# First norm of a fused block: squares summed over channel blocks by accumulating f32 matmuls instead of VectorE reductions

## The chip, the cores and the metric

One Trainium2 chip, all 8 cores. Every core runs the same program on its own 2 of the 16 batches; the cores exchange nothing. The metric is the device time in microseconds of the slowest core.

## What is computed

The reference builds 128 tokens of 1,024 channels per batch from a state-space kernel, appends 32 text tokens, and puts the 160 tokens through attention and a routed feed-forward layer, each behind a layer norm. What the change touches is the first norm, ahead of attention (h has shape 16 x 160 x 1024):

```
def _layernorm(x, axis=-1, eps=1e-05):
    m = jnp.mean(x, axis=axis, keepdims=True)
    v = jnp.var(x, axis=axis, keepdims=True)
    return (x - m) / jnp.sqrt(v + eps)
...
    h = _L0_tok_ref(L0_tok_log_dt, x, L0_tok_B, L0_tok_inv_A_real, L0_tok_A_imag, 1024)
    h = jnp.concatenate([h, txt], axis=1)
    h = h + _L0_attn_ref(_layernorm(h, axis=-1), L0_attn_Wq, L0_attn_Wk, L0_attn_Wv, L0_attn_Wo)
    h = h + _L0_ffn_ref(_layernorm(h, axis=-1), ...)
```

## The kernel before, in words

Everything is held with channels on the 128 partitions: the 1,024 channels are KB = 8 blocks, and a tile such as `h2` is [128, 8, 320] for 8 blocks and 2 x 160 tokens. A mean over channels is therefore a sum over the 8 blocks, followed by a matmul with `avg`, a 128 x 128 f32 matrix of 1/1024, which sums over partitions and leaves the mean on every partition of a PSUM bank.

The program is written engine by engine: each engine has its own list of instructions in the order of the code, and semaphores connect them. No scheduler moves anything. A wait holds up all that stands behind it on its engine.

The norms are worked in parts. Parts 0 and 1 are the first norm: part 0 is the first 96 tokens of both batches (192 columns), part 1 is the last 32 tokens and the 32 text tokens of both (128 columns). Parts 2 and 3 are the second norm, one per batch (160 columns). For parts 0 and 1 the stations are:

- `token_sums` (L1278, VectorE) sums `h2` over blocks, `first_mean` (L523, TensorE) averages it;
- `centre` (L1363, VectorE) subtracts the mean into `xc` (it shows as `qs`, whose memory it uses), four blocks at a time;
- `squares` (L932, ScalarE) squares each half into `xsq`, which lies in the memory of `x1` and shows as `x`;
- `sums_of_squares` (L1357, VectorE) sums each half over its 4 blocks into `square_part` (shown as `prod`), and `variance` (L544, TensorE) multiplies the two sums with `avg`, accumulating into the bank var0 or var1;
- `root` (L936 and L938, ScalarE) takes (var + eps) to the power -1/2 by a logarithm and an exponential, `newton` (L1375 to L1379, VectorE) refines it, and `normalise` (L1384, VectorE) multiplies `xc` by it;
- `high_x` (L946, ScalarE) writes the high f16 half of the result to `x1[:, 0]`, `low_x` (L1389, VectorE) the low half to `x1[:, 1]`. Since `x1` lies over `xsq`, `high_x(0)` first waits until all squares were read (`square_sum` at 4);
- `qk_product(4)` (L535 to L537, TensorE) starts the projections when `x_ready` is at 3.

The order around this place, by engine, is

```
TensorE:  first_mean(0), turned(6), turned(7), first_mean(1), variance(0), variance(1), qk_product(4), ...
VectorE:  centre(0), token_sums(3), mean_used(0), centre(1), sums_of_squares(0), mean_used(1),
          sums_of_squares(1), newton(0), normalise(0, xc), newton(1), normalise(1, xc), low_x(0), low_x(1), ...
ScalarE:  tokens(6), squares(0, [0]), tokens(7), squares(0, [1]), squares(1), root(0), root(1), high_x(0), high_x(1), ...
```

`turned` (L446) transposes the last state-space results, also as f32 matmuls, and `kernels` (L428) forms them.

Of the kernel before, what the change touches and what calls it, by code (L numbers as in the profile page):

```python
# [26 lines left out]
DIM, T, KB = 1024, 320, 8  # L27
# [36 lines left out]
def fusion_kernel(nc, D, out_d):  # L64
    with ExitStack() as ctx, ExitStack() as early, ExitStack() as late:
# [3 lines left out]
        def sem(name):  # L69
            return ctx.enter_context(nc.semaphore(name))  # L70
# [11 lines left out]
        ident, avg = sb("ident", [P, P]), sb("avg", [P, P])  # L82
# [10 lines left out]
        square_part = [prod[:, 2 + h, :] for h in range(2)]  # L93
# [50 lines left out]
        xsq = x1[:, :, :, :].rearrange("p a k t -> p (a k t)").bitcast(F32).rearrange("p (k t) -> p k t", k=KB)  # L144
# [20 lines left out]
        xsq2 = kvflat[:, KB * T:KB * T + KB * TB].rearrange("p (k t) -> p k t", k=KB)  # L165
# [34 lines left out]
        sum_ready, square_sum, part_sum, centred, squared, log_ready, root_ready, norm_ready, hi_made, x_ready = (  # L200
            sem(n) for n in ("sum_ready", "square_sum", "part_sum", "centred", "squared", "log_ready", "root_ready", "norm_ready", "hi_made", "x_ready"))
# [11 lines left out]
        def batches(m, cols):  # L213

            names = "p (b t) -> p b t" if len(m.shape) == 2 else "p k (b t) -> p k b t"
            m = m.rearrange(names, b=CH)
            return m[:, :, cols] if len(m.shape) == 3 else m[:, :, :, cols]
# [7 lines left out]
        def columns(n, m):  # L225


            if n < 2:
                return batches(m, (slice(0, GH * (GROUPS - 1)), slice(GH * (GROUPS - 1), TB))[n])
            return m[:, CB[n - 2]] if len(m.shape) == 2 else m[:, :, CB[n - 2]]  # L230

        def count_of(n):
            return GH * (GROUPS - 1) if n == 0 else TB - GH * (GROUPS - 1)

        def bank_columns(n, ps):
            return ps[:, 0:CH * count_of(n)].rearrange("p (b t) -> p b t", b=CH) if n < 2 else ps[:, 0:TB]
# [20 lines left out]
        def full(eng, name):  # L257

            ps, written, _, n = place(name)
            eng.wait_ge(written, n + 1)  # L260
            return ps
# [106 lines left out]
        def _(pe):  # L368
            mm = nc.tensor.matmul
# [5 lines left out]
            for gr in range(GROUPS):  # L375
                rows = slice(GH * gr, GH * gr + GH)
                for t in range(3):
                    last = mm(psum[0:96, gr, 0:128], select[rows, t, :], terms[rows, t, :, :].rearrange("p a n -> p (a n)"),
                              start=(t == 0), stop=(t == 2))
# [99 lines left out]
            for n in range(4):  # L479
                last = transpose(ms[:, 128 * n:128 * n + 128], xf[:, n // 2, n % 2, :, :].rearrange("p a m -> p (a m)"), ident[:, :])  # L480
# [29 lines left out]
            def bank(name):  # L510
                ps, written, freed, n = place(name)
                if n >= 1:
                    pe.wait_ge(freed, n)
                elif name in LATE:

                    pe.wait_ge(sa_free[LATE.index(name)], last_scores(LATE.index(name)))
                return ps, written
# [13 lines left out]
            def split_product(out, w_hi, w_lo, x, ready=None):  # L531
# [5 lines left out]
                    last = mm(out, w_lo(k), x[:, 0, k, :], start=False, stop=(k == KB - 1))  # L537
                return last

            def variance(n):  # L540
                ps, f = bank(f"var{n}")
                for h in range(2):
                    pe.wait_ge(square_sum, 2 * n + h + 1)
                    last = mm(bank_columns(n, ps), avg[:, :], columns(n, square_part[h]), start=(h == 0), stop=(h == 1))  # L544
                last.then_inc(f, 1)

# [113 lines left out]
                last.then_inc(f, 1)  # L660


            variance(0)
            variance(1)
            qk_product(4)
            for j in range(4):
                qk_product(j)
# [161 lines left out]
        def _(act):  # L829
# [95 lines left out]
            def squares(n, halves=(0, 1)):  # L925
                dst = columns(n, xsq) if n < 2 else xsq2
                if n == 3:

                    act.wait_ge(square_sum, 6)
                for h in halves:  # L930
                    act.wait_ge(centred, 2 * n + h + 1)
                    A(dst[:, HALVES[h]], columns(n, xc)[:, HALVES[h]], ACT.Square).then_inc(squared, 1)  # L932
# [7 lines left out]
            def high_x(n):  # L940
                if n == 0:

                    act.wait_ge(square_sum, 4)
                for h, k in enumerate(HALVES):
                    act.wait_ge(norm_ready, 2 * n + h + 1)
                    A(columns(n, x1[:, 0])[:, k], columns(n, xc)[:, k], ACT.Copy).then_inc(hi_made, 1)  # L946
# [93 lines left out]
            for b in range(CH):  # L1040
# [5 lines left out]
                ps = full(act, f"routT{b}")  # L1046
# [5 lines left out]
                for n, third in enumerate(THIRDS):  # L1052
                    ps = full(act, f"os{b}{n}")
# [140 lines left out]
        def _(dve):  # L1194
            v = nc.vector
# [155 lines left out]

            def sums_of_squares(n):

                src = columns(n, xsq) if n < 2 else xsq2
                for h, k in enumerate(HALVES):
                    dve.wait_ge(squared, 2 * n + h + 1)
                    v.tensor_reduce(columns(n, square_part[h]), src[:, k].rearrange("p k b t -> p b t k" if n < 2 else "p k t -> p t k"),  # L1357
                                    AX.X, ALU.add).then_inc(square_sum, 1)

            def centre(n):  # L1360
# [32 lines left out]
            token_sums(3)  # L1393
            mean_used(0)
            centre(1)
            sums_of_squares(0)
            mean_used(1)
            sums_of_squares(1)
            newton(0)
            normalise(0, xc)  # L1400
            newton(1)
# [173 lines left out]
            ps = full(dve, "first")  # L1575
# [142 lines left out]
```

## Time and profile before

| | us |
|---|---|
| median of 3 runs | 264.7 (264.5 to 264.71) |
| the profiled execution's own time | 263.5 |
| its span, slowest core (core 3) | 261.5 |
| spans of the eight cores | 257.4 to 261.5 |
| busy in that span: TensorE / VectorE / ScalarE / GpSimd | 193.8 / 184.4 / 114.9 / 81.4 |

A span runs from a core's first to its last instruction; 2.0 us of the execution's own time lie outside it. Rows of the timeline give the start in us from the start of the span, the time until the last instruction of the row ends, the engine, the line, the operation with its operands, and in brackets how long the engine had been idle and what released it. An f32 matmul shows as two weight loads (engine PEld) and two matmul records: it goes through the array in two passes. The granted clock (PEclk) is the share of TensorE's 2.4 GHz: 0.50 is 1.2 GHz, 1.00 is 2.4 GHz, and a value between them says that the level changed inside the stretch.

### The profile page before, as it was taken

To read this page: it belongs to the slowest core of one execution; us is meant where nothing else is said; L and a number is where in the kernel's file an instruction comes from. 1 tells how busy PE (TensorE), PEld (TensorE's weight loads), DVE (VectorE), ACT (ScalarE), POOL (GpSimd) and SP (SyncE) were. 2 spreads that over 40 slices of the span, in tenths; PEclk is the share of its full clock that TensorE was granted. 3 is DMA by queue.
4 is the path that set the end of the run, shared out by engine and by line. 5 is a ranking of instruction groups with operands and counts; after the bars stand their busy time and mean duration, and the time that the engine had idled before them with its cause. 6 is when DMAs were issued, how large, how long until landed. Compare 5 with 4: busy or idle time off the path is not lost.

```text
span 261.5 us, 5475 instructions; the slowest of 8 cores (257.4 to 261.5 us)
## 1 busy us (share of the span) xinstructions
PE 193.8 (74%) x2310; PEld 141.6 (54%) x2310; DVE 184.4 (71%) x304; ACT 114.9 (44%) x149; POOL 81.4 (31%) x94
## 2 busy tenths in 40 slices
PE   0188766466752349999991899975997999798795
PEld 0021653254641227777781885442467978786594
DVE  3873999938678996873174069789455886887974
ACT  1278745246763484111110069754852871151400
POOL 0588484365503000886440000011341121030100
PEclk9995795757895559999999599999799999999999
DMA  6989900000000000039999100000296000000022
GB/s 137 298 223 316 295 6 3 0 3 0 6 3 0 0 0 3 0 87 207 231 236 235 29 4 2 2 3 2 93 351 232 4 0 3 4 0 25 28 79 75
DMA packets 13374, 21.04 MB, mean 80 GB/s; under 512 B 3595, under 2 KB 12430, under 8 KB 12558
## 3 DMA queue, kind: packets, MB, share of 16 engines
q1 hardware_dynamic: 13350, 20.70, 29.8%
q8 instruction: 18, 0.29, 0.5%
q14 instruction: 6, 0.05, 0.1%
HBM read 16.88 MB, written 1.31 MB: 70 GB/s over the span
## 4 chain that ended last, share of the span: by engine, by line
DVE 33%; PE 31%; issue 13%; DMA 8%; ACT 7%; POOL 4%; SPq 2%; DVEq 0%; POOLq 0%
DMA raw<-in_wo 4%; PE psum L535 4%; PE psum L536 4%; PE psum L537 3%; DMA qs<-in_we 3%; DVE prod L1357 2%; PE psum L456 2%; PE psum L779 2%; PE psum L428 2%; PE psum L778 2%; DVE g L1272 2%; DVE wo L1468 2%; PE psum L408 2%; DVE mxa L1427 2%; DVE gt L1273 2%
## 5 line engine op out<-in xcount | busy, mean ns | idle before, releaser
L535 PE MATMUL psum<-x,wqk 128*128 128x320 f16 x80 | 24.6, 307 | 7.5 <-DVE x L1389 7.5
L536 PE MATMUL psum<-x,wqk 128*128 128x320 f16 x80 | 24.6, 308 | 0.0
L537 PE MATMUL psum<-x,wqk 128*128 128x320 f16 x80 | 24.5, 307 | 0.0
L723 PE MATMUL psum<-x,wo 128*128 128x160 f16 x104 | 21.8, 233 | 1.5 <-DVE h L1576 1.5
L725 PE MATMUL psum<-x,wo 128*128 128x160 f16 x104 | 21.8, 233 | 0.0
L724 PE MATMUL psum<-x,wo 128*128 128x160 f16 x104 | 21.8, 233 | 0.0
L1158 POOL TENSOR_TENSOR x<-att,x 128x512 f16<-128x512 f32 (+1 forms) x4 | 5.5, 1366 | 50.8 <-ACT x L1001 50.8
L778 PE MATMUL psum<-x,wqk 128*128 128x160 f16 x128 | 18.4, 233 | 0.0
L779 PE MATMUL psum<-x,wqk 128*128 128x160 f16 x128 | 18.4, 233 | 0.0
L968 ACT ACTIVATE rt<-att 128x640 f16<-128x640 f32 x5 | 3.7, 737 | 31.1 <-POOL att L1150 20.9
L1149 POOL TENSOR_TENSOR att<-prod 128x320 f32<-128x320 f32 x5 | 8.4, 1679 | 27.8 <-DVE prod L1416 27.8
L1126 POOL TENSOR_TENSOR wo<-lw,wo 128x1024 f32<-128x1024 f32 x5 | 13.9, 2778 | 7.8 <-ACT lw L866 7.8
L987 ACT ACTIVATE rawkv<-psum,fac 128x512 f32<-128x512 f32 x24 | 14.7, 690 | 1.1 <-PE psum L624 0.6
L980 ACT ACTIVATE wo<-raw,scale 128x2048 f16<-128x2048 f32 x4 | 7.8, 1998 | 15.4 <-DVE dq L1301 15.4
L456 PE MATMUL psum<-raw 128*128 128x128 bf16 x128 | 9.7, 248 | 6.4 <-DMA raw<-in_wo 6.4
L535 PEld LDWEIGHTS psum<-x,wqk 128*128 128x128 f16 x80 | 8.0, 101 | 11.1 <-issue 7.8
L446 PE MATMUL psum<-ident,xf 128*64 128x64 f32 x128 | 6.2, 251 | 9.6 <-ACT h L879 4.9
L456 PEld LDWEIGHTS psum<-raw 128*128 128x128 bf16 x128 | 9.5, 113 | 6.8 <-DMA raw<-in_wo 6.5
L778 PEld LDWEIGHTS psum<-x,wqk 128*128 128x128 f16 x128 | 12.5, 98 | 0.6 <-issue 0.5
L779 PEld LDWEIGHTS psum<-x,wqk 128*128 128x128 f16 x128 | 12.5, 98 | 0.1
L428 PE MATMUL psum<-wo,g 128*32 128x64 f32 x256 | 11.7, 282 | 0.4 <-issue 0.4
L1427 DVE TENSOR_REDUCE mxa<-psum 128x4 f32<-128x512 f32 x16 | 10.3, 682 | 2.1 <-PE psum L588 1.9
(265 smaller groups left out, 608.4 us busy)
## 6 DMA issues: line engine op xcount, KB each, us to landing
raw<-in_wq SPq DMA_DIRECT2D x1, 4096.0 KB, 18.5
raw<-in_wo SPq DMA_DIRECT2D x4, 1024.0 KB, 10.3
raw<-in_wf SPq DMA_DIRECT2D x1, 4096.0 KB, 17.6
qs<-rt SPq DMA_DIRECT2D x24, 80.0 KB, 6.5
out<-h SPq DMA_DIRECT2D x8, 160.0 KB, 1.9
rawkv<-in_wk SPq DMA_DIRECT2D x1, 1024.0 KB, 9.6
rawkv<-in_wv SPq DMA_DIRECT2D x1, 1024.0 KB, 11.7
grid<-in_grid SPq DMA_DIRECT2D x1, 840.0 KB
```

The costliest lines, as they stand in the source:

```text
L428: last = mm(by_steps[q % 2][r:r + 32, h // 4, :], part[:, gr % 2, LH * (q % 2) + h, :, :].rearrange("p i c -> p (i c)"), ampL[:, LH * q + ...
L456: last = mm(grams[n], block_, block_, start=(i == 0), stop=(i == len(todo) - 1))
L535: mm(out, w_hi(k), x[:, 0, k, :], start=(k == 0), stop=False)
L536: mm(out, w_hi(k), x[:, 1, k, :], start=False, stop=False)
L537: last = mm(out, w_lo(k), x[:, 0, k, :], start=False, stop=(k == KB - 1))
L723: mm(ps[:, 0:TB], wo[:, 0, k, c], x[:, 0, k, :], start=(k == 0), stop=False)
L724: mm(ps[:, 0:TB], wo[:, 0, k, c], x[:, 1, k, :], start=False, stop=False)
L725: last = mm(ps[:, 0:TB], wo[:, 1, k, c], x[:, 0, k, :], start=False, stop=(k == KB - 1))
L778: mm(ps[:, 0:TB], wf[:, k, c], x2[:, 0, k, CB[b]], start=(k == 0), stop=False)
L779: last = mm(ps[:, 0:TB], wf[:, k, c], x2[:, 1, k, CB[b]], start=False, stop=(k == KB - 1))
L987: A(pf[:, 4 * (n % 2) + g, :], ps, ACT.Exp, scale=fac[:, 0:1]).then_inc(score_free(f"S{n}{g}"), 1)
L1427: v.tensor_reduce(mxa[:, b, kv, :], ps.rearrange("p (h k) -> p h k", h=4), AX.X, ALU.max).then_inc(score_free(f"M{kv}{b}"), 1)
```

## The change

For parts 0 and 1 TensorE now reads the squares themselves: 8 accumulating f32 matmuls with `avg`, one per channel block, in place of 2 matmuls over sums that VectorE had made. VectorE's four reductions of the first norm go. The second norm keeps its reductions; its semaphore values shift because the first norm no longer counts on `square_sum`. `high_x(0)` now waits for the bank var1 to be full, since TensorE is the last reader of the squares.

```
+            def first_variance(n):
+
+                ps, f = bank(f"var{n}")
+                for k in range(KB):
+                    if k % 4 == 0:
+                        pe.wait_ge(squared, 2 * n + k // 4 + 1)
+                    last = mm(bank_columns(n, ps), avg[:, :], columns(n, xsq)[:, k], start=(k == 0), stop=(k == KB - 1))
+                last.then_inc(f, 1)
+
             def variance(n):
                 ps, f = bank(f"var{n}")
                 for h in range(2):
-                    pe.wait_ge(square_sum, 2 * n + h + 1)
+                    pe.wait_ge(square_sum, 2 * (n - 2) + h + 1)
...
-            variance(0)
-            variance(1)
+            first_variance(0)
+            first_variance(1)
...
                 if n == 3:
 
-                    act.wait_ge(square_sum, 6)
+                    act.wait_ge(square_sum, 2)
...
             def high_x(n):
                 if n == 0:
 
-                    act.wait_ge(square_sum, 4)
+                    full(act, "var1")
...
             centre(1)
-            sums_of_squares(0)
             mean_used(1)
-            sums_of_squares(1)
             newton(0)
```

In TensorE's list between the last `first_mean` (L523) and the first projection (L535), with `psum<-prod` the product over VectorE's sums and `psum<-x` the product over the squares:

```order
 L523 MATMUL psum<-sums,avg 128x128 [waits sum_ready]
-L544 MATMUL psum<-prod,avg 128x192 [waits square_sum] x2
-L544 MATMUL psum<-prod,avg 128x128 [waits square_sum] x2
+L546 MATMUL psum<-x,avg 128x192 [waits squared]
+L546 MATMUL psum<-x,avg 128x192 x3
+L546 MATMUL psum<-x,avg 128x192 [waits squared]
+L546 MATMUL psum<-x,avg 128x192 x3
+L546 MATMUL psum<-x,avg 128x128 [waits squared]
+L546 MATMUL psum<-x,avg 128x128 x3
+L546 MATMUL psum<-x,avg 128x128 [waits squared]
+L546 MATMUL psum<-x,avg 128x128 x3
 L535 MATMUL psum<-x,wqk 128x320 [waits x_ready,pj_free0,lo_k]
```

Four matmuls that each waited for VectorE become sixteen that wait for ScalarE once per four.

In VectorE's list from the second `centre` (`qs<-h,psum`) to the first `newton`, before:

```order
L1363 TENSOR_TENSOR qs<-h,psum 128x8x64 [waits centred,pj_full1]
L1363 TENSOR_TENSOR qs<-h,psum 128x8x64
L1357 TENSOR_REDUCE prod<-x 128x2x96 [waits squared] x2
L1357 TENSOR_REDUCE prod<-x 128x2x64 [waits centred,squared]
L1357 TENSOR_REDUCE prod<-x 128x2x64 [waits squared]
L1375 TENSOR_TENSOR prod<-prod 128x2x96 [waits root_ready,pj_full2]
L1376 SCALAR_TENSOR_TENSOR prod<-psum,prod 128x2x96 [waits dve_chain]
```

and with the change, where the lines are eight or nine higher:

```order
L1371 TENSOR_TENSOR qs<-h,psum 128x8x64 [waits centred,pj_full1]
L1371 TENSOR_TENSOR qs<-h,psum 128x8x64
L1383 TENSOR_TENSOR prod<-prod 128x2x96 [waits centred,root_ready,pj_full2]
L1384 SCALAR_TENSOR_TENSOR prod<-psum,prod 128x2x96 [waits dve_chain]
L1386 TENSOR_SCALAR prod<-prod 128x2x96 [waits pj_free2]
```

The first `newton` now stands right behind the second `centre`; the instructions behind it keep their order.

## Rows read from the trace of the kernel before

**Rows 1.** Spans and granted clock of all cores.

```profile
core 1: 261.3 us, clock 0.895
...
core 3: 261.5 us, clock 0.883
core 4: 257.4 us, clock 0.881
```

**Rows 2.** Chain of waits that ended last, core 3: start us, us, what.

```profile
80.14 0.81 PE psum L523 x2
...
83.55 1.46 DVE prod L1357
85.01 0.04 issue
85.06 1.02 PE psum L544 x2
...
86.10 0.43 ACT prod L936
...
87.02 0.37 DVE prod L1375
...
92.76 2.35 DVE x L1389 x3
95.11 0.14 issue
95.25 0.43 PE psum L535
```

**Rows 3.** Timeline of VectorE and ScalarE, core 3.

```profile
82.17 4.70 DVE L1357 TENSOR_REDUCE prod<-x 128x192 f32<-128x768 f32 x4
...
88.50 1.83 DVE L1384 TENSOR_TENSOR qs<-qs,prod 128x768 f32<-128x768 f32 x2
...
78.91 0.83 ACT L932 ACTIVATE x<-qs 128x768 f32<-128x768 f32 x1
81.69 1.23 ACT L932 ACTIVATE x<-qs 128x512 f32<-128x512 f32 x2 [1.95 <-DVE qs L1363]
...
89.55 1.65 ACT L946 ACTIVATE x<-qs 128x768 f16<-128x768 f32 x2 [1.07 <-DVE qs L1384]
```

**Rows 4.** Timeline of TensorE, core 3, at half clock and at full clock.

```profile
80.14 0.80 PE L523 MATMUL psum<-sums,avg 128*128 128x128 f32 x2 [2.13 <-DVE sums L1278]
83.69 1.00 PE L544 MATMUL psum<-prod,avg 128*128 128x192 f32 x2 [2.76 <-DVE prod L1357]
...
210.84 0.51 PE L732 MATMUL psum<-sums,avg 128*128 128x160 f32 x2 [0.20 <-POOL sums L1180]
211.19 0.44 PE L734 MATMUL psum<-h,avg 128*128 128x160 f32 x2
```

**Rows 5.** Timeline of TensorE, core 3, the longest run of f32 matmuls.

```profile
213.21 2.34 PE L741 MATMUL psum<-qs,wg 128*8 128x160 f32 x16
```

**Rows 6.** Windows, core 3: us, busy by engine (x count), PEclk, DMA share, GB/s.

```profile
62.00:64.00 2.00, 0.08 (x1) 0.00 (x0) 1.85 (x3) 1.89 (x3) 1.58 (x1) 1.00 0.00 0
64.00:66.00 2.00, 1.50 (x35) 1.41 (x39) 0.39 (x1) 0.70 (x3) 1.84 (x1) 0.53 0.03 8
66.00:68.00 2.00, 2.00 (x100) 2.00 (x96) 1.93 (x2) 0.49 (x3) 0.52 (x1) 0.62 0.00 0
68.00:70.00 2.00, 1.57 (x88) 1.37 (x79) 2.00 (x3) 1.98 (x2) 1.04 (x1) 1.00 0.02 4
```

**Rows 7.** Timeline of TensorE, core 3, in the same stretch.

```profile
64.50 1.12 PE L446 MATMUL psum<-ident,xf 128*64 128x64 f32 x16 [2.42 <-ACT h L879]
65.55 0.44 PE L428 MATMUL psum<-wo,g 128*32 128x64 f32 x8
```

**Rows 8.** Windows around the first projections, cores 1, 3 and 4 in turn.

```profile
94.00:96.00 2.00, 0.52 (x3) 0.32 (x4) 2.00 (x4) 2.00 (x2) 0.00 (x0) 0.50 0.00 0
...
100.00:102.00 2.00, 2.00 (x13) 1.32 (x12) 0.93 (x3) 1.22 (x1) 0.00 (x0) 0.80 0.03 8
...
80.00:88.00 8.00, 4.33 (x10) 2.50 (x10) 6.90 (x10) 2.24 (x5) 1.42 (x2) 0.50 0.00 0
...
98.00:100.00 2.00, 2.00 (x16) 1.38 (x15) 2.00 (x1) 2.00 (x2) 0.00 (x0) 0.94 0.03 8
...
92.00:94.00 2.00, 1.12 (x5) 0.68 (x6) 2.00 (x4) 2.00 (x2) 0.00 (x0) 0.50 0.00 0
...
98.00:100.00 2.00, 2.00 (x14) 1.31 (x13) 0.85 (x2) 0.62 (x1) 0.00 (x0) 0.84 0.00 0
```

More of the change, by code:

```diff
@@ L1352, in sums_of_squares @@
             def sums_of_squares(n):
-                src = columns(n, xsq) if n < 2 else xsq2
                 for h, k in enumerate(HALVES):
                     dve.wait_ge(squared, 2 * n + h + 1)
-                    v.tensor_reduce(columns(n, square_part[h]), src[:, k].rearrange("p k b t -> p b t k" if n < 2 else "p k t -> p t k"),
+                    v.tensor_reduce(columns(n, square_part[h]), xsq2[:, k].rearrange("p k t -> p t k"),
                                     AX.X, ALU.add).then_inc(square_sum, 1)
```

## The prediction

> **What bounds the kernel now.** I read the cores first [rows 1]. The spans run from 257.4 to 261.5 us, and the slowest two, cores 3 and 1, are 0.2 us apart, so a gain on one core alone would be worth little; it has to come on all of them, and it can, since they run the same program. Next I read the chain that ended last on core 3 [rows 2]. In the first norm it runs from the second mean on TensorE (80.14) to a reduction on VectorE that ends at 85.01, to the second product with the averaging matrix (85.06 to 86.08), to ScalarE's logarithm at 86.10, to the refinement on VectorE at 87.02, and on to the first projection at 95.25. So the four reductions lie on the path: 4.70 us of VectorE [rows 3], of which the first two, for part 0, decide when var0 is full, and the two for part 1 end at 86.87, just ahead of the refinement (82.17 plus 4.70). Nothing else ends later there. Behind 95.25 TensorE works through the projections, and later stages follow from them, so I count what is gained at 95.25 as gained at the end.
>
> The third thing to see is the clock. From 80 to 88 us core 3 was granted 0.50, the lower level, 1.2 GHz [rows 8]. The price of any matmul added in this stretch is the price at half clock, unless the added work itself brings the clock up.
>
> **The change, part by part.** *Removed:* four reductions, 4.70 us of VectorE. VectorE has nothing to put in their place: the next instruction in its list is the refinement of part 0, which needs var0 through ScalarE. By themselves they give nothing; what counts is when var0 is full. *Removed:* four matmuls over the sums, replaced below.
>
> *Added for part 0:* 8 matmuls of 192 columns, 16 passes. Price of a pass: the longest unbroken run of f32 matmuls, 16 records of 160 columns at full clock, took 2.34 us [rows 5]. A matmul outlasts its pass by a tail: the pair that began at 211.19 took 0.44 [rows 4], two passes and a tail, so 14 further passes took 1.90: 0.136 us a pass, and a tail of 0.17. For 192 columns that is 0.163 at full clock and 0.326 at half. A single matmul at half clock agrees: 1.00 us [rows 4] is 0.65 for two passes, and 0.35 for the first weight load and the tail, some 0.15 and 0.2. So the part takes 16 x 0.326 = 5.2 us at half clock, 2.6 at full. It cannot start before TensorE is through with the second mean (80.14 plus 0.80, of which the last 0.2 is tail in which the next pass already runs), so at 80.75 or so. The squares it needs are there: ScalarE ended the second half of part 0 at 79.74 and began part 1 at 81.69, done at 82.92 [rows 3]. At half clock var0 is full at 80.75 + 5.2 + 0.2 = 86.15, against 86.08 before. **At half clock the exchange is nil**: TensorE takes as long for the squares as VectorE and TensorE together took.
>
> *Does the clock stay at half?* Here I use what the clock did elsewhere. On core 3 the f32 matmuls of the state-space stage began at 64.50 after 2.4 us of idling, ran nearly unbroken, and the clock, 0.53 in the stretch 64 to 66 and 0.62 in 66 to 68, is 1.00 from 68 [rows 6, 7]. A share of 0.62 over 2 us is 0.48 us at full, so it rose at 67.5, 3.0 us after the work began; it was all f32 work. At the projections core 3 began at 95.25 and has 0.94 in 98 to 100, which puts the rise at 98.2, 3.0 us later. Core 1 began at 95.48 (0.52 us busy in 94 to 96) and has 0.80 in 100 to 102: 100.8, 5.3 us later. Core 4 began at 92.88 and rose at 98.6, 5.8 us later [rows 8]. So under unbroken work the rise came 3.0 to 5.8 us after the start. In the changed kernel unbroken work starts with the second mean at 80.14 and lasts until part 1 is done, so the rise falls between 83.1 and 85.9. Every microsecond of half-clock work behind it takes half as long: the passes would end at 85.95 at half clock, so a rise at 83.1 saves 1.4 us, at 85.9 nothing, at the middle, 84.5, **0.7 us**. I take the middle, since the three delays at the projections spread over the whole interval.
>
> *Added for part 1:* 8 matmuls of 128 columns, 16 passes of 0.109 at full clock, 0.217 at half: 1.7 or 3.5 us behind part 0. At full clock var1 is full some 1.9 us behind var0, near 87.3; had the clock stayed at half it would be 86.0 + 3.5 + 0.2 = 89.65. The refinement of part 1 stands behind the normalisation of part 0, which ended at 90.33 (88.50 plus 1.83) [rows 3], and ScalarE needs some 0.8 us before it (0.43 for the logarithm [rows 2] and near as much for the exponential). So part 1 is covered at full clock by over 1 us, and even at half clock it lands within 0.15 us of its time. *The new wait:* high_x(0) now waits for var1 full. Queued behind it on ScalarE are high_x(1) and the conversions of the weights. But root(1), just ahead of it, already waits for var1, so nothing is delayed that was not delayed before; at half clock it would start near 90.5 instead of 89.55 and end, 1.65 us on [rows 3], at 92.1, and its taker, low_x(0), starts only at 92.76 [rows 2]. Nothing. *Shifted semaphore values of the second norm:* the same order, nothing. *What is late next:* with var0 earlier, the chain var0, ScalarE, VectorE stays what it is and moves as a whole.
>
> *Sum against the profiled execution:* span 261.5 less 0.7 = 260.8, own time 263.5 less 0.7 = 262.8. The median of the runs, 264.7, stands 1.2 above the profiled execution; the same 0.7 off it gives **264.0 us**.
>
> **The rivals.** *A: the clock does not rise in time.* The passes begin after TensorE had idled for 2.1 us and had only one mean [rows 4], and the interval of delays ends where part 0 ends. For it: the four products of before left the clock at 0.50 up to 88. Against: they had gaps, in which they waited for the sums; 4.33 us of those 8 were busy, the mean included [rows 8]. Then var0 keeps its time, part 1 costs up to 0.15: 264.7 to 264.9. Chance 0.17.
>
> *B, slower: the weight loads are not hidden.* The same 128 x 128 f32 matrix is loaded again for every pass. If a load of 0.15 us stood ahead of each pass at half clock, a pass would take 0.48, and 16 of them 7.6: with the rise at 84.5, 8 passes before it and 8 at 0.26 behind it, var0 comes at 86.7, 0.6 us late; without a rise, 2.3 us late. Middle: 1.3, 266.0 us. It decides from a pass of about 0.40 us on, at which 84.5 is no longer early enough. Against it: two f32 products with this very matrix followed each other at 210.84 and 211.19 [rows 4], four passes from 210.84 to 211.63; four passes of 0.136, one load and one tail make 0.8, four loads would make 1.1. That was at full clock. Chance 0.09. The Trainium skill's page TensorE: Matmul & The Clock Gate, section Weight-path perf modes, says that the fast weight load is on only where the weights are not FP32, which speaks against many small f32 products; the rows say that the slower load still fits behind a pass. By that rule with no overlap the sum would be rival B's.
>
> *C: the whole gain of the removed reductions.* If TensorE ran at full clock from the start, part 0 would take 2.6 us, var0 would be full at 83.5, 2.6 us earlier: 262.1 us. Against it: the clock is at 0.50 throughout 80 to 88 on core 3, and the slowest core sets the time. Chance 0.05. The Trainium skill's page VectorE: DVE Perf Modes, section Rules for kernel authors, calls `tensor_reduce` on a hot path the slowest VectorE operation and says to restructure; that is right of the 4.70 us [rows 3], but by it alone the gain would be C's, and the rows put TensorE's own time in the way.
>
> *D: half is given back at the projections.* If their clock rises at the same moment as before although they start 0.7 us earlier, the time gained is spent at half clock and only 0.35 is left: 264.35. For it: the delays there differ from core to core by 2.8 us with no cause in the order of the work. Against: it can as well come sooner. Chance 0.13.
>
> **How the numbers follow.** My forecast (0.4 to 1.4 us gained, middle 0.7) has 0.56, A 0.17, D 0.13, B 0.09, C 0.05. A measurement of this kernel can tell about 0.2%, 0.53 us, from no change. Faster by more: nine tenths of the forecast and C, 0.55. Within: the rest of the forecast, A and D, 0.36. Slower: B, 0.09. The range runs from 262.9 (a gain of 1.4, and 0.4 more if the projections' clock comes up sooner) to 265.1 (A's 264.9 and the 0.2 by which the runs shown differ). It leaves out B and C and a little of the tails, some 0.17.
>
> **What would show it.** In the new profile: 32 f32 records of the squares in one unbroken run behind the second mean; records of 192 columns spaced by 0.33 us until the granted clock goes to 1.00 between 83 and 86, then by 0.16; no VectorE reduction there; the logarithm of part 0 at some 85.4 instead of 86.10; root(1) well ahead of the refinement of part 1; the first projection near 94.5. A clock of 0.50 until 88 would mean A, a spacing of 0.48 would mean B, a spacing of 0.16 from the first pass C, a first projection earlier by 0.7 at an unchanged end D. If the logarithm came earlier by over 2 us, or the projections started later than before, I would be wrong in the price of a pass.

## The result and the profile after

The changed kernel took **270.17 us** (median of 5 runs, 269.33 to 272.87) against 264.7 us for the kernel before in the same session: a ratio of **1.0261 [1.0207, 1.0316]**. The profiled execution is the median one, 270.17 us. A run is called disturbed below when one pair of cores has a mean clock under 0.845 (such pairs lie at 0.77 to 0.84, the others at 0.88 to 0.95): all five runs of the changed kernel are, so this ratio sets disturbed runs against undisturbed ones and does not price the work of the change by itself. The cores are read first again.

```profile
core 0: 267.8 us, clock 0.825
core 1: 266.5 us, clock 0.805
core 2: 255.9 us, clock 0.927
core 3: 258.9 us, clock 0.900
core 4: 268.0 us, clock 0.825
core 5: 268.2 us, clock 0.825
core 6: 267.6 us, clock 0.818
core 7: 266.6 us, clock 0.818
```

The picture is split. Six cores, the pairs 0 and 1, 4 and 5, 6 and 7, are slower than any core before; cores 2 and 3 are faster (core 3 was 261.5 in [rows 1]). Something costs six cores some 10 us and spares two that run the same program. So the profile is read twice: the spared cores for what the change does, the others for what was lost.

**The spared core 3.** The chain of waits that ended last, from 79 us on (start us, us, what), which answers to [rows 2]:

```profile
79.60 0.80 PE psum L523 x2
80.40 4.50 PE psum L546 x16
...
84.92 0.43 ACT prod L945
...
85.84 0.37 DVE prod L1383
...
91.58 2.35 DVE x L1397 x3
93.94 0.14 issue
94.07 0.42 PE psum L535
```

The reductions are gone, and the squares on TensorE (L546) stand in their place. From the second mean to ScalarE's logarithm it is 84.92 - 79.60 = 5.32 us, where it was 86.10 - 80.14 = 5.96 [rows 2]; to the first projection 14.47 where it was 15.11. Both are 0.64 shorter. That the projection came 1.18 us earlier on the clock is for the other half no work of the change: the mean itself came 0.54 earlier. On the other seven cores the stretch from mean to logarithm is 4.69 to 4.81 us, against 5.79 to 5.97 before, so the gain there is about 1.2.

Core 3's timeline shows the burst (the unbroken f32 matmuls of the squares), the two instructions between which part 1 is covered, and `high_x(0)` with its new wait:

```profile
80.19 6.47 PE L546 MATMUL psum<-x,avg 128*128 128x192 f32 x32
...
86.70 0.37 ACT L945 ACTIVATE prod<-psum,eps 128x128 f32<-128x128 f32 x1 [0.97 <-PE psum L546]
...
88.37 1.65 ACT L955 ACTIVATE x<-qs 128x768 f16<-128x768 f32 x2 [0.95 <-DVE qs L1392]
...
89.06 0.28 DVE L1383 TENSOR_TENSOR prod<-prod 128x128 f32<-128x128 f32 x1
```

The 32 records are one unbroken run. Part 1's logarithm starts at 86.70 and its taker at 89.06. `high_x(0)` starts at 88.37, and what released it is VectorE's normalisation (L1392), not the bank var1. Windows of TensorE on the same core (stretch: us, busy (x count), granted clock, DMA share, GB/s):

```profile
80.00:84.00 4.00, 4.00 (x14) 0.50 0.00 0
84.00:88.00 4.00, 2.67 (x21) 0.99 0.00 0
...
96.00:100.00 4.00, 4.00 (x25) 0.78 0.00 0
```

The clock was at its lower level to 84, and 0.99 over 84 to 88 puts the rise at 84.08: 4.5 us behind the mean. On the other seven cores the same windows put it 3.2 to 3.8 us behind theirs.

**A disturbed core.** Windows of TensorE on core 0:

```profile
98.00:100.00 2.00, 2.00 (x17) 1.00 0.00 0
100.00:102.00 2.00, 2.00 (x15) 0.88 0.00 0
102.00:110.00 8.00, 8.00 (x51) 0.81 0.00 0
110.00:140.00 30.00, 30.00 (x205) 0.81 0.83 206
...
180.00:190.00 10.00, 8.20 (x65) 0.71 0.30 105
...
260.00:262.00 2.00, 2.00 (x28) 0.81 0.18 60
262.00:264.00 2.00, 2.00 (x30) 0.94 0.07 22
```

And core 2 in the same execution, with all engines' busy times ahead of the clock (PE, PEld, DVE, ACT, POOL):

```profile
102.00:110.00 8.00, 8.00 (x61) 5.76 (x60) 7.18 (x8) 0.74 (x1) 6.44 (x3) 1.00 0.00 0
110.00:140.00 30.00, 26.69 (x228) 20.25 (x226) 14.72 (x29) 3.54 (x5) 15.02 (x13) 1.00 0.91 216
```

Core 0 has the full clock from 98 to 100. It is granted 0.88 in 100 to 102 and 0.81 from then on, to 262 and a bit (0.94 in 262 to 264 is two thirds of a stretch at 1.00), but for 3.4 us at 0.50 from 182.4 on, which the 0.71 of 180 to 190 holds. 0.81 is neither of the two levels, it lies between them. Here a value between the levels does not say, as was assumed ahead of the prediction, that the level changed inside the stretch: it stands unchanged over 110 to 140. In 102 to 110 both cores are busy throughout, and core 0 gets through 51 matmuls where core 2 gets through 61. All six slow cores (0, 1 and 4 to 7) go down between 100.6 and 101.4 us and come up between 262.6 and 263.3. The projections' cadence says the same. Core 0's timeline, then core 2's:

```profile
120.15 0.34 PE L536 MATMUL psum<-x,wqk 128*128 128x320 f16 x1
120.32 0.34 PE L537 MATMUL psum<-x,wqk 128*128 128x320 f16 x1
```

```profile
120.01 0.30 PE L536 MATMUL psum<-x,wqk 128*128 128x320 f16 x1
120.14 0.30 PE L537 MATMUL psum<-x,wqk 128*128 128x320 f16 x1
```

From 102.3 to 109.5 us core 0 starts 44 of them in 7.21 us, one every 0.164, and core 2 starts 53 in 7.20, one every 0.136: 0.83 of the pace. The gaps are even, 0.163 to 0.166 on core 0 and 0.135 to 0.136 on core 2, so this is one steady pace and no mix of the two levels. Had TensorE bounded all of the 158 us at 0.81, 158 x 0.19 = 30 us would be lost; core 0 ends 11.9 us behind core 2, so in the rest of the time other engines or transfers were what it waited for.

So the local step worked, and a clock that the profile before never shows took the time back several times over. In the other four runs of the changed kernel it struck other pairs: 2 and 3 with 6 and 7 in the second, 0 and 1 alone in the third. One pair is enough, as the slowest core sets the time.

### The profile page after: what moved, and what is told of

The parts are those of the page before. It is cut to its first block, busy times and chain, and to the rows that moved or that the text cites. A ratio compares the mean times of both kernels' runs of the same rounds, so it can differ in the third digit from the quotient of the medians.

```text
span 268.2 us, 5519 instructions; the slowest of 8 cores (255.9 to 268.2 us)
## 1 busy us (share of the span) xinstructions
PE 217.4 (81%) x2334; PEld 158.8 (59%) x2334; DVE 182.8 (68%) x300; ACT 115.3 (43%) x149; POOL 83.0 (31%) x94
## 4 chain that ended last, share of the span: by engine, by line
PE 57%; DVE 28%; ACT 6%; issue 5%; DMA 1%; POOL 1%; DVEq 0%
PE psum L535 5%; PE psum L536 5%; PE psum L537 5%; PE psum L732 3%; PE psum L734 3%; PE psum L733 3%; PE psum L788 3%; PE psum L787 3%; PE psum L428 3%; PE psum L408 2%; DVE wo L1474 2%; DVE g L1281 2%; DVE gt L1282 2%; PE psum L572 2%; PE psum L573 2%
## 5 line engine op out<-in xcount | busy, mean ns | idle before, releaser
L535 PE MATMUL psum<-x,wqk 128*128 128x320 f16 x80 | 27.1, 339 | 7.4 <-DVE x L1397 7.4
L536 PE MATMUL psum<-x,wqk 128*128 128x320 f16 x80 | 27.2, 340 | 0.0
L537 PE MATMUL psum<-x,wqk 128*128 128x320 f16 x80 | 27.1, 339 | 0.0
L732 PE MATMUL psum<-x,wo 128*128 128x160 f16 x104 | 25.7, 256 | 0.7 <-DVE h L1582 0.7
L734 PE MATMUL psum<-x,wo 128*128 128x160 f16 x104 | 25.7, 256 | 0.0
L733 PE MATMUL psum<-x,wo 128*128 128x160 f16 x104 | 25.7, 256 | 0.0
L787 PE MATMUL psum<-x,wqk 128*128 128x160 f16 x128 | 21.4, 254 | 0.0
L788 PE MATMUL psum<-x,wqk 128*128 128x160 f16 x128 | 21.4, 254 | 0.0
L535 PEld LDWEIGHTS psum<-x,wqk 128*128 128x128 f16 x80 | 8.7, 109 | 12.0 <-issue 7.6
L787 PEld LDWEIGHTS psum<-x,wqk 128*128 128x128 f16 x128 | 13.7, 108 | 0.7 <-issue 0.7
L788 PEld LDWEIGHTS psum<-x,wqk 128*128 128x128 f16 x128 | 13.8, 108 | 0.1
L428 PE MATMUL psum<-wo,gt 128*32 128x64 f32 x256 | 11.2, 270 | 1.4 <-issue 1.4
L732 PEld LDWEIGHTS psum<-x,wo 128*128 128x128 f16 x104 | 11.4, 110 | 1.0 <-DVE h L1582 0.9
L446 PEld LDWEIGHTS psum<-ident,xf 128*64 128x64 f32 x128 | 5.5, 169 | 10.7 <-issue 10.3
```

Source lines behind the costliest of these rows:

```text
L428: last = mm(by_steps[q % 2][r:r + 32, h // 4, :], part[:, gr % 2, LH * (q % 2) + h, :, :].rearrange("p i c -> p (i c)"), ampL[:, LH * q + ...
L446: last = mm(by_channels[q][64 * odd:64 * odd + 64, 64 * n:64 * n + 64].rearrange("p (h n) -> p h n", h=4), steps[:, n, :], pick, start=Tru ...
L535: mm(out, w_hi(k), x[:, 0, k, :], start=(k == 0), stop=False)
L536: mm(out, w_hi(k), x[:, 1, k, :], start=False, stop=False)
L732: mm(ps[:, 0:TB], wo[:, 0, k, c], x[:, 0, k, :], start=(k == 0), stop=False)
L733: mm(ps[:, 0:TB], wo[:, 0, k, c], x[:, 1, k, :], start=False, stop=False)
```

## The experiments

Three theories. *Chip* ("chance" in the recorded expectations): a granted 0.81 comes and goes with the chip, and the five runs were bad luck. *Burst*: the 32 f32 matmuls ahead of the projections bring it on by themselves. *Onset*: it depends on how TensorE comes to the projections, that is on how early they start and at which clock. The expectations call it "early clock" and later split it: "early step" blames a rise soon behind their start, "two steps" a rise that follows the one in the squares by some 13.6 us. Four chips were used, chip 2 in two sessions and the others in one each, so a chip and its hour can't be told apart. The medians are of all runs; a ratio is of comparable runs against the kernel before on the same chip, with its 95% interval, and is missing where there were too few.

| kernel | chip | disturbed | median us | ratio |
|---|---|---|---|---|
| before | 1 / 2 / 2 / 3 / 4 | 5 of 23 / 1 of 24 / 0 of 23 / 1 of 17 / 0 of 23 | 265.4 / 263.79 / 263.55 / 264.59 / 264.25 | |
| changed, again | 1 | 6 of 7 | 269.6 | |
| changed, again_2 | 3 | 4 of 7 | 268.58 | |
| changed, again_3 | 2 | 0 of 12 | 263.13 | 0.9963 [0.9927, 0.9999] |
| changed, again_4 | 4 | 0 of 12 | 263.24 | 0.9955 [0.9929, 0.9981] |
| burst_alone | 1 | 4 of 12 | 265.36 | 0.997 [0.9922, 1.0018] |
| run_ahead | 2 | 0 of 12 | 263.15 | 0.9978 [0.9951, 1.0005] |
| run_ahead_2 | 3 | 1 of 12 | 263.76 | 0.9983 [0.9948, 1.0018] |
| late_projections | 2 | 0 of 12 | 265.28 | 1.0042 [1.0013, 1.007] |
| late_projections_2 | 3 | 0 of 6 | 266.87 | 1.0114 [1.0057, 1.0171] |
| late_projections_3 | 4 | 0 of 12 | 266.28 | 1.0053 [1.0029, 1.0077] |
| later_3_6 | 2 | 1 of 6 | 267.65 | 1.0131 [1.008, 1.0182] |
| part0_only | 2 | 0 of 12 | 262.91 | 0.9944 [0.9908, 0.9979] |
| filler | 1 | 0 of 8 | 262.67 | 0.9917 [0.9882, 0.9952] |
| clock_held | 2 | 0 of 7 | 261.07 | 0.99 [0.9865, 0.9936] |
| clock_held_2 | 3 | 0 of 6 | 260.58 | 0.986 [0.9817, 0.9904] |
| bf16_squares | 1 | 0 of 11 | 261.83 | 0.9887 [0.9855, 0.9918] |
| bf16_held | 2 | 0 of 6 | 258.93 | 0.9807 [0.9768, 0.9845] |
| bf16_held_2 | 2 | 1 of 6 | 258.65 | 0.9787 [0.9742, 0.9831] |

### The changed kernel again, unedited

> The changed kernel once more, unedited. What stands to be told apart: in its first profile the cores 2 and 3 ended 2.2 to 2.6 us earlier than before (255.9 and 258.9 against 258.1 and 261.5 us), while the other six held a granted clock of 0.81 from about 101 to 262 us and ended at 266.5 to 268.2. Chance (the chip happened to be in that state): most runs near 262.5 us, no core at 0.81. Burst (the unbroken f32 matmuls of the squares bring the lower level on) and early clock (the projections' clock now comes up about 3.0 to 3.7 us after their start on every core, before it took up to 5.8 on five of eight): 269 to 273 us in nearly every run, some pair of cores at 0.81, the untouched cores at 254 to 260.

> The changed kernel unedited, as the control for the three beside it: the last four runs were on another chip than the four before, and there the kernel before itself showed 0.81 in 1 run of 24, against 5 of 23. If 0.81 belongs to the change on any chip: in most runs, 269 to 271 us. If it belongs to the chip and the change together: rare where the kernel before shows it rarely, and then about 262.5 us, 1.5 to 2 us under the kernel before.

> The changed kernel unedited, as the control on the chip of this call: 0.81 on some cores in half of the runs or more, those at 268 to 272 us, the others at 263 to 264.

> The changed kernel unedited, as the control of its neighbour. On a chip of the first kind 0.81 in half of the runs or more, 268 to 272 us; on one of the second kind in none, 262 to 264 us. Both kinds have been seen; the kernel before shows which it is only weakly (5 of 23 and 1 of 17 against 1 of 47).

On chips 1 and 3, 10 of 14 runs were disturbed, with 6 of 40 for the kernel before beside them; on chips 2 and 4 none of 24 were, with 1 of 70. With the five runs of the result the changed kernel has 15 of 43, the kernel before 7 of 115 (of its five in the result's session only the times are on record, 264.42 to 265.76, and they are counted as undisturbed). Both halves count. How often 0.81 appears goes with the chip, so the chip theory has its share, though no chip is simply free of it: chip 2 shows it in 3 runs of other kernels of the table. And where it is frequent, the changed kernel meets it far more often, so it isn't luck alone: over all four chips it is 10 of 38 against 7 of 110, which has a chance of 0.002 if the two kernels were alike and the runs independent. Where it stays away, the change is slightly faster, by 0.37% and 0.45%, some 1.0 and 1.2 us; both intervals end just below 1. The four undisturbed runs on chips 1 and 3 agree in sign but for one: 262.92, and 263.08, 263.64 and 266.13, where the undisturbed runs of the kernel before have medians of 265.04 and 264.54.

### The burst alone

To the kernel before, the same 16 f32 matmuls are added, into a bank that nobody reads; the reductions stay.

```
+            def burst(n):
+                for k in range(KB):
+                    if k % 4 == 0:
+                        pe.wait_ge(squared, 2 * n + k // 4 + 1)
+                    mm(bank_columns(n, sa[0]), avg[:, :], columns(n, xsq)[:, k], start=(k == 0), stop=(k == KB - 1))
...
+            burst(0)
             variance(0)
+            burst(1)
             variance(1)
...
                     act.wait_ge(square_sum, 4)
+                    full(act, "var1")
```

> The kernel before, with the sixteen f32 matmuls of the squares added into a bank that nobody reads; the reductions stay, and the variance still comes from them, so the first projection starts near 95.2 us as before. The added result is not used. Burst: some cores at 0.81 from about 100 us on, 268 to 272 us. Early clock: the projections start when they did, their clock comes up at scattered times, no core at 0.81, 264.5 to 265.5 us. Chance: 264.5 to 265.5 us.

Core 3's timeline of TensorE:

```profile
79.68 3.98 PE L545 MATMUL psum<-x,avg 128*128 128x192 f32 x16
83.50 1.15 PE L551 MATMUL psum<-prod,avg 128*128 128x192 f32 x4
84.48 1.95 PE L545 MATMUL psum<-x,avg 128*128 128x128 f32 x16
86.27 0.61 PE L551 MATMUL psum<-prod,avg 128*128 128x128 f32 x4
94.04 0.43 PE L535 MATMUL psum<-x,wqk 128*128 128x320 f16 x1 [7.16 <-DVE x L1399]
```

The burst is there, without a gap, and so is the early rise in the squares; only the path still goes through the reductions. On the same chip and beside the same runs of the kernel before, 4 of 12 were disturbed against 5 of 23, and 6 of 7 for the changed kernel. So the burst by itself does not bring the rate of the changed kernel (a gap as wide as that between 6 of 7 and 4 of 12 has a chance of 0.04 if the two are alike); whether it raises the rate a little, so few runs can't tell. It costs no time that can be told either (0.997 [0.9922, 1.0018]): TensorE waits there anyway, and what counts is when var0 is full.

### The start of the projections

*run_ahead*: the kernel before, with a filler of five f32 matmuls of 128 columns with `avg`, into a bank that nobody reads, placed just ahead of the first projection, so that the clock comes up sooner there. *late_projections*: the changed kernel, with two additions of VectorE (unused) ahead of the low half of x, so that the projections start later though the burst is unchanged.

```
             variance(1)
+            pe.wait_ge(norm_ready, 4)
+            filler(5)
             qk_product(4)
```

```
             normalise(1, xc)
+            for _ in range(2):
+                link(v.tensor_tensor(prod[:, 2:4, :], h2[:, 0:2, :], h2[:, 2:4, :], ALU.add))
             low_x(0)
```

> The kernel before with 5 f32 matmuls of 128 columns between the last normalisation (92.8 us) and the first projection (95.2 us), into a bank that nobody reads; no squares on TensorE. Unbroken work then starts 2.4 us earlier, so the projections' clock should come up 0.5 to 3.8 us after their start in place of 3.0 to 5.8, worth 1.2 us on a core. Early step: 0.81 in most runs, 267 to 271 us. Two steps and burst: 0.81 as rare as in the kernel before, the others at 263 to 264.5 us.

> The kernel before with 5 f32 matmuls just ahead of the projections, beside the control. Early step: 0.81 as often as in the control, clearly more often than in the kernel before. Two steps and burst: as rare as in the kernel before, and then 0.5 us or so under it.

> The changed kernel with two further VectorE additions (640 columns, about 0.73 us each, their result is not used) between the last normalisation and the low halves, so that the projections start about 1.4 us later, near 95.5 us, and the squares are as in the change. Where things stand: 0.81 showed on some pair of cores in 11 of 12 runs of the changed kernel, 5 of 23 of the kernel before, 4 of 12 with the squares' matmuls added to it, none of 8 with the filler and none of 11 with bf16 squares. Three theories are left. Early step: it comes when the projections' clock goes from half to full within 3.0 to 4.6 us of their start on both cores of a pair, while VectorE and ScalarE still convert weights. Two steps: it comes when the clock was up in the norm, was given up, and comes up again some 13.6 us after it first did. Burst: the unbroken f32 squares at full clock set it off by themselves, and it shows later. Early step: the clock now comes up 5 to 7 us after the start, 0.81 in 1 run of 5 or fewer, the rest at 264.5 to 266 us. Two steps and burst: 0.81 in most runs, 269 to 273 us.

> The changed kernel with the projections 1.4 us later, beside its control. Early step: 0.81 clearly rarer than in the control, the rest near the kernel before or 1 us above it. Two steps and burst: as often as in the control.

> The changed kernel with the projections 1.4 us later, beside its control. If the time of the rise counts: 0.81 clearly rarer than in the control, where the control shows it, and 265 to 267 us. If only the chip counts: as often as in the control. If the control shows none, nothing follows.

With run_ahead the clock rises 1.4 to 3.1 us behind the first projection in its two profiles, as early as in the changed kernel or earlier, and 1 of 24 runs was disturbed, on chip 3 this 1 of 12 beside 4 of 7 for the changed kernel (a chance of 0.04 if the two were alike): an early rise at the projections doesn't seem to be enough. The late projections keep the burst, and on chip 3 none of 6 was disturbed, with 4 of 7 beside it for the changed kernel, a chance of 0.05 if the two were alike. Together with clock_held_2 (below), which keeps the burst as well, it is 0 of 12 against 4 of 7; if the three were alike, all four would fall among those 7 with a chance of (7·6·5·4)/(19·18·17·16) = 0.009, though these two kernels were put together after their results were known. So it looks as if what follows the burst matters, which speaks for the onset theory; but late projections are no cure, they cost 0.4 to 1.1%. The chain of core 4, the slowest, in late_projections:

```profile
91.89 0.75 DVE prod L1410
...
92.66 0.83 DVE prod L1410
...
96.10 0.42 PE psum L535
```

and its windows:

```profile
96.00:100.00 4.00, 3.90 (x15) 0.50 0.02 4
100.00:102.00 2.00, 2.00 (x13) 0.78 0.00 0
```

The two additions cost 1.6 us, and the rise now comes at 100.9, 4.8 us behind the start: the delay is paid once on the path and again at half clock.

*later_3_6* has five of these additions in place of two, to shift the start further; *part0_only* sums the squares of part 0 on TensorE and those of part 1 on VectorE as before.

```
-            first_variance(1)
+            variance(1)
...
             mean_used(1)
+            sums_of_squares(1)
             newton(0)
```

> The changed kernel with five VectorE additions ahead of the low halves in place of two, whose result is not used: the projections start 3.6 us later than in the change, near 97.7 us. By the rows of the other runs their clock should then come up 2.9 to 3.8 us after they start, as in the change, but 17.07 us after it came up in the squares, in place of 13.65. If the delay after the start counts: 0.81 as often as in the control. If the interval between the two rises counts: as rare as in the kernel before. Without 0.81 the time is 263.5 + 3.6 = 267 us.

> Half of the change: part 0 through TensorE's squares, part 1 through VectorE's reductions as before. The f32 run is 3.3 us of half-clock work shorter, var0 comes as early, the projections start as in the change. If the amount of f32 work at full clock counts: 0.81 rarer than in the control. If only the two rises count: as often. Without 0.81: 263 to 264 us.

Neither settles the trigger. The later start gave two cases in one kernel: the rise came 2.7 to 2.9 us behind the start on four cores and 5.5 to 5.6 on the other four, and one run of 6 was disturbed on a chip where the changed kernel had none of 12. part0_only had none, but then neither had its control. Its time says something else: 0.9944 [0.9908, 0.9979] beside 0.9963 [0.9927, 0.9999] for the whole change, so the gain comes from part 0 and part 1 adds nothing that can be measured.

### Holding the clock up

*filler*: the kernel before with 16 such matmuls behind the second product, to bridge the wait until the projections. *clock_held*: the changed kernel with 6, 6 and 5 of them, in three places.

```
             variance(1)
+            filler(16)
             qk_product(4)
```

```
             first_variance(1)
+            filler(6)
+            pe.wait_ge(norm_ready, 2)
+            filler(6)
+            pe.wait_ge(norm_ready, 4)
+            filler(5)
             qk_product(4)
```

> The kernel before, with 16 f32 matmuls of 128 columns put behind the last variance product, where TensorE idles from 87.7 to 95.2 us, into a bank that nobody reads. They end by 94.8 at half clock, so the first projection starts when it did, but the clock should be up when it starts, which by the rows of before is worth 1.5 us (3.0 us at half clock) to 2.9 us (5.8 us) on each core: 262.3 us if nothing else happens. Early clock: TensorE at full clock together with VectorE and ScalarE on all cores brings 0.81 on some cores, 267 to 271 us. Burst: here too f32 matmuls run unbroken, so 0.81 as well, though later than the burst of the change. Neither right: no core at 0.81, about 262.3 us.

> The changed kernel with 17 f32 matmuls of 128 columns in three groups (6 behind the squares, 6 behind the normalisation of part 0, 5 behind that of part 1), into a bank that nobody reads, so that the clock that the squares brought up is still up when the projections start near 94 us. Early step and two steps: no core at 0.81, since the clock comes up only once and before the projections; 1.2 us from the earlier start and 1.5 us or more from the clock, 261.5 to 262.3 us. Burst: the squares are as in the change, so 0.81 in most runs, 266 to 270 us.

> The changed kernel with the clock held up to the projections, beside its control. Early step and two steps: no 0.81, about 2.7 us under the kernel before (261.07 against 263.79 us in the last runs). Burst: 0.81 as often as in the control.

Timeline of TensorE on core 3 with the filler, then its windows:

```profile
87.92 5.09 PE L543 MATMUL psum<-h,avg 128*128 128x128 f32 x32
95.65 0.30 PE L535 MATMUL psum<-x,wqk 128*128 128x320 f16 x1 [2.64 <-DVE x L1395]
```

```profile
88.00:92.00 4.00, 4.00 (x26) 0.66 0.00 0
92.00:96.00 4.00, 1.36 (x13) 1.00 0.00 0
```

The work that nobody needs brings the clock up at 90.7; it is still up at 95.65, 2.6 us after the filler ended, and the first projection takes 0.30 us instead of 0.43 [rows 2]. This alone, on the kernel before, gains 0.83%, more than the change does on its good chips. clock_held gains 1.0 and 1.4%, with no disturbed run of 13. But it holds the clock through the start of the projections on only four cores in one profile and five in the other. Core 3 in the first, timeline and window:

```profile
92.47 0.42 PE L535 MATMUL psum<-x,wqk 128*128 128x320 f16 x1 [1.05 <-DVE x L1407]
```

```profile
92.00:96.00 4.00, 3.53 (x14) 0.57 0.00 0
```

Here the clock is back at its lower level when the projections start (0.42, and 0.57 over the stretch), although TensorE worked until 91.4.

### The squares in bf16

The squares and a copy of the averaging matrix are kept in bf16, so each square is rounded more coarsely than in the change; bf16_held adds fillers of 10, 6 and 5.

```
-        xsq = x1[:, :, :, :].rearrange("p a k t -> p (a k t)").bitcast(F32).rearrange("p (k t) -> p k t", k=KB)
+        xsq = x1[:, 1, :, :].bitcast(BF16)
+        avgb = x1[:, 0, 0, 0:P].bitcast(BF16)
...
-                    last = mm(bank_columns(n, ps), avg[:, :], columns(n, xsq)[:, k], start=(k == 0), stop=(k == KB - 1))
+                    last = mm(bank_columns(n, ps), avgb, columns(n, xsq)[:, k], start=(k == 0), stop=(k == KB - 1))
...
             channels(3)
+            v.tensor_copy(avgb, avg[:, :])
```

> The changed kernel with the squares written as bf16 and multiplied with a bf16 copy of the averaging matrix: one pass a block in place of two slower ones, 8 x 0.16 us at half clock for part 0 in place of 8 x 0.65. So var0 is full near 82.2 us in place of 84.7, the run of matmuls is 2.2 us long and ends before the clock can come up, and the first projection starts some 2.6 us earlier than in the changed kernel, near 91.5 us. Burst: the long f32 run is gone, no core at 0.81, 261 to 262 us. Early clock: the projections again start behind an idle stretch, their clock comes up 3.0 to 5.8 us later at scattered times as before, no core at 0.81, 261 to 262 us. If cores show 0.81 here, neither of the two is the cause, but the earlier start itself.

> The kernel with bf16 squares and, behind them, 21 f32 matmuls of 128 columns in three groups (10, 6 and 5, placed as in the run above), so that the clock is up when the projections start near 91.6 us. No theory expects 0.81. The clock at the start of the projections is worth 1.5 to 2.5 us on the 261.8 us of bf16 squares alone: 259.5 to 260.5 us. Should 0.81 show here, holding the clock is no cure and the count of the filler alone was luck.

> The bf16 squares with the clock held up to the projections, once more on the chip of this call: no 0.81, 4.5 to 5.5 us under the kernel before (258.9 against 263.8 us in the last run), whatever the control shows.

Timeline of TensorE on core 3, bf16_held:

```profile
79.63 1.49 PE L547 MATMUL psum<-x 128*128 128x192 bf16 x8
81.28 1.20 PE L547 MATMUL psum<-x 128*128 128x128 bf16 x8 [0.16 <-ACT x L952]
82.28 5.39 PE L553 MATMUL psum<-h,avg 128*128 128x128 f32 x32
88.43 1.38 PE L553 MATMUL psum<-h,avg 128*128 128x128 f32 x10 [0.76 <-DVE qs L1404]
90.86 0.30 PE L536 MATMUL psum<-x,wqk 128*128 128x320 f16 x1 [1.05 <-DVE x L1409]
```

Eight records of 192 columns instead of 16, started 0.16 us apart at half clock where the f32 ones stood 0.32 apart, and so 1.49 us instead of the 4.50 on core 3, of which the last 0.8 already ran at full clock. From the mean (79.04) to the first projection it is 11.82 us, 3.3 less than before, and the projections start at full clock, here on all eight cores in both profiles. That is the best version found: 258.93 and 258.65 us, 0.9807 and 0.9787. It isn't safe from 0.81 either: one run of 12 was disturbed, at 265.94.

bf16_squares bears on the trigger too. It has the projections still earlier than the change (91.77 us on core 3), again from half clock, and no long f32 burst; on chip 1 none of its 11 runs was disturbed, beside 6 of 7 for the changed kernel (a chance of 0.0004 if the two were alike). An early start from half clock alone is therefore not enough either. On six of its cores the rise comes 4.6 to 5.2 us behind the start and on two 2.9 to 3.1, so it does not tell apart whether the burst or the time of the rise was what it lacked.

## Why the prediction was wrong

*The exchange on the path: right.* The reductions left the chain, the squares took their place, and at half clock it is nearly nil, as the small gain on core 3 shows.

*The price of a pass: right.* Core 3's records start 0.32 us apart before the rise and 0.163 behind it; 0.326 and 0.163 were forecast. Rival B, weight loads that don't hide, is out, and so is C, full clock from the first pass.

*The rise of the clock: right in kind, put too late on most cores.* It was put 3.0 to 5.8 us behind the mean, and the middle was taken. It came after 4.5 us on core 3, where the gain is 0.64 for a forecast 0.7, and after 3.2 to 3.8 on the seven others, where it is about 1.2. In the four undisturbed profiles of the same kernel it came after 2.9 to 3.8 us on 24 cores and after 4.3 to 4.7 on 8, so that core 3 came out so near to 0.7 is luck. Rival A is out.

*Part 1 and the new wait cost nothing: right.* Its logarithm starts at 86.70, forecast "near 87.3", 2.4 us ahead of its taker, of which ScalarE's two steps need some 0.7; and `high_x(0)` waits for VectorE as before. Part0_only confirms it from the other side.

*The clock at the projections: D is out, with the opposite sign.* The rise there comes 3.0 to 3.7 us behind the start on all eight cores (2.9 to 3.8 on the 32 of the undisturbed profiles), where it was 2.9 to 5.8 before, a mean of 3.2 instead of 4.5. Half of the difference, 0.65 us, is time gained; with the 1.2 on the path it agrees with the mean span of the cores in undisturbed runs, 1.5 to 2.2 us shorter on chips 2 and 4. The sum had no term for this; only the end of the range allowed 0.4 for it.

*The step that failed* is the sentence "Behind 95.25 TensorE works through the projections, and later stages follow from them, so I count what is gained at 95.25 as gained at the end". It takes for granted that TensorE has the same clock there as before. Behind 101 us it was 0.81 on six cores for 158 of 162 us, and they end 266.5 to 268.2 us after their start where cores 2 and 3 end at 255.9 and 258.9. None of the rivals was about the clock of the stages behind the change, since the profile before never stands at 0.81, and the largest loss that was priced is B's 1.3 us. The Trainium skill's page TensorE: Matmul & The Clock Gate, section Seeing it yourself, states that a peak-current limit takes a whole die to 13/16 of the clock once three of its cores run dense matmuls, and holds it while the load lasts. 13/16 is 0.8125, and the trace agrees with that level (0.81). It differs on the rest: pairs of cores go down, not dies (cores 2 and 3 kept 1.00 beside 0 and 1), it ended on cores 4 to 7, a whole die, at 262.9 to 263.3 us while TensorE was still busy on all four, and in 108 of 115 runs of the kernel before all eight cores ran the same dense matmuls without it. It should have stood among the rivals.

*What is shown and what is open.* Shown: the loss is the 0.81; how often it comes differs between chips, or their sessions; and the change draws it more often (10 of 14 against 6 of 40 on chips 1 and 3, 10 of 38 against 7 of 110 on all four). Argued from small counts: that neither the burst alone nor an early, half-clock start alone brings that rate, that it takes the two together, and that a held clock mostly avoids it (1 of 33 with filler, clock_held and bf16_held, though 19 of these were on chip 2, where 0.81 is rare anyway). Open: what sets it off in a given run and on a given pair, and whether the delay between the two rises of the clock counts. That the five runs of the result fell on a chip of that kind is inferred from the counts; on chips 2 and 4 the same kernel measured 0.4% faster.

## What to carry to other kernels

A gain read on one stretch is a gain at the end only if the stages behind it keep their clock: compare the granted clock of every core behind the change, not only beside it, and repeat on more than one chip before believing a few per cent in either direction. Where TensorE must wait between two dense stretches, matmuls that nobody needs can be worth more than the work one takes off the path: here 0.8% by themselves. And a sum moved from VectorE to TensorE should be priced at the clock of the stretch that it lands in, and by what a record takes: in bf16, with coarser squares, the same sums took 1.49 us for 4.50.

## What the runs showed of the hardware

A third granted clock, 0.81, held on pairs of cores (0 and 1, 2 and 3, 4 and 5, 6 and 7). In the one profile that has it, it lasted some 162 us, with 3.4 us at 0.50 within, and ended at 262.6 to 263.3 us, while TensorE was still busy (2.00 of 2.00 us in 262 to 264 on core 0). It falls upon the kernel before too, in 7 of 115 runs, at 269.9 to 273.1 us.

An f32 matmul of 192 columns makes two records, started 0.32 us apart at half clock and 0.163 at full, where a bf16 one makes a single record of 0.16 at half clock; the 128 x 128 weight load of each f32 record runs beside the record before it and adds nothing to that. And a clock once raised didn't stay up equally long on all cores under the same fillers: in clock_held three of eight had lost it at the first projection, and a fourth lost it 0.2 us later.
